# An LSTM layer on one core: block products shared 84 and 84, o scaled on ScalarE, h and o handled by halves, early sums and scales spread

## The chip, the core and the metric

The kernel runs on one core of a Trainium2 chip. A core has TensorE (matrix products into PSUM), VectorE, ScalarE and GpSimd (elementwise work), and queues that move data by DMA; each engine has its own stream of instructions, and they wait for each other by semaphores. The metric is the device time of one execution in microseconds (us). Before: median 680.01 of 3 runs (679.57 to 681.69).

## The reference

An LSTM layer over 128 steps for 32 sequences of width 512, with the layer's input added to its output. All inputs and outputs are fp32; the initial h is a condition vector, the initial c is zero.

```python
xz = einsum('ntd,dk->ntk', x, Wx) + b          # (32, 128, 2048)
def step(carry, xz_t):
    prev_h, prev_c = carry
    ai, af, ao, ag = split(xz_t + prev_h @ Wh, 4, axis=1)
    next_c = sigmoid(af) * prev_c + sigmoid(ai) * tanh(ag)
    next_h = sigmoid(ao) * tanh(next_c)
    return (next_h, next_c), next_h
return x + swapaxes(scan(step, (h0, 0), swapaxes(xz, 0, 1))[1], 0, 1)
```

## The kernel before

**Layout.** The 128 partitions of a gate tensor are 4 slices of the hidden width by 32 sequences; its 512 columns are the gates i, f, o, g, 128 each. Six PSUM buffers `z[0..5]` hold the sums of six steps; step t uses `z[t % 6]`. A product of h with Wh is 4 x 4 matmuls (4 pieces of the contraction, 4 slices), each with 32 columns of weights loaded and 512 columns streamed.

**Precision.** Steps 0 to 6 use fp32 matmuls (`plain_h`). From step 7 on (N32 = 7) each factor is split into two fp16 parts, a high and a low one, with power-of-two scales, and a product is three: hi x hi, hi x lo, lo x hi, so 48 matmuls for h (`h_part`, lines 243 to 254: first the 16 with Wh's high part, in two halves that wait for one half of hT_hi each, then 16 with Wh's low part, then 16 with hT_lo).

**The part of x.** For steps up to 27 (TS = 28) x times Wx is computed step by step, some five steps ahead, from `x_hi` and `x_lo` (48 matmuls of 512 columns; `x_part`). `split_x` makes both on VectorE for two steps at a time. From step 28 on two steps are taken as a pair, and their two rows of the product with Wx as a 2 x 2 block product by Strassen's scheme in Winograd's form: 7 block products, each 24 matmuls of 256 columns (3 terms of hi and lo, 2 pieces, 4 slices), 168 in all for a pair. They fill TensorE while the cell of a step is computed: `even_block` is issued behind the h product of an even step, `odd_block` behind that of an odd one. The block product of row 2 (`b21`) is cut: its terms 0 and 1 (16 matmuls) run in the odd block, its term 2 (8) in the even one, so that the even block has 80 matmuls and the odd one 88. The sums of x are made on VectorE (`x_sums`), the sums of Wx (`t_sum`, eight of them, in place) and their fp16 parts (`t_half` on ScalarE, `t_rest` on VectorE) once in the early steps.

**The cell.** ScalarE waits for the step's products (`z_done`), then does sigmoid of i and f and tanh of g by halves, sigmoid of o whole, and tanh of c by halves when c has been transposed (`gates`, lines 380 to 391). VectorE (`cell`, lines 599 to 628) does f*c, i*g, the add, the 32 x 32 transposes of c by halves, and between them one transpose of the whole o; it waits for that transpose before it goes on. `scaled_h` then makes hT_hi by halves and the fp32 hT with an instruction of two multiplications (tanh(c) times the scale, times o), and hT_lo as the difference. `output` adds x.

**Order.** The order on each engine is written out by hand. Behind a step's cell VectorE and ScalarE have a schedule of early work by step number t:
- ScalarE: t 1 to 4, two pieces each of Wh's high part (128 x 1024); each step up to 21, the seed of the buffer of step t + 6 with the bias; t 5 to 11, means of |x| (`x_mean`, two a step); t 14 to 21, `t_half`.
- VectorE: t 0, the last but one of Wx's low parts; t 1, the first scales (`common_scales(0)`, a row of small instructions each waiting for the one before), `split_x` for step 7, Wx's last low part (`split_lo(0, 7)`), for which TensorE waits ahead of its first fp16 product of x; t 2 to 5, two low parts of Wh each; t 6 to 13, `t_sum`; t 12 and 13, also the second scales; t 15 to 22, `t_rest`; t 20, also the bias of the pairs (`pair_bias`, four instructions in a row). At each even t from 2 to 20, last of all, `split_x` for two steps.

Steps 30 to 119 are a loop of 15 rounds of six steps on each engine; the rest is unrolled.

Of the kernel before, what the change touches and what calls it, by code (L numbers as in the profile page):

```python
# [5 lines left out]
def lstm_residual_kernel(nc: bass.Bass, xT: bass.AP, h0T: bass.AP, wx: bass.AP, wh: bass.AP,  # L6
# [21 lines left out]
    NS = 4  # L28
# [34 lines left out]
    with ExitStack() as ctx:  # L63
# [68 lines left out]
        bias_o_ready = sem("bias_o_ready")  # L132
# [4 lines left out]
        o_ready = sem("o_ready")  # L137
        fc_ready = sem("fc_ready")
# [30 lines left out]
        bias_o = w32[0][:, 2 * W + 3 * H2:2 * W + 3 * H2 + G]  # L169
# [48 lines left out]
        def _(pe):  # L218
# [37 lines left out]
            def block_product(u, part, first, b_hi, b_lo, terms=(0, 1, 2)):  # L256

                for term in terms:
                    a, b = ((xa_hi, b_hi), (xa_hi, b_lo), (xa_lo, b_hi))[term]
                    for i in range(KC // 2):  # L260
                        for j in range(NS):
                            mm = pe.matmul(z[u][j * B:(j + 1) * B, part * H2:(part + 1) * H2],  # L262
                                           a[:, first + i * B:first + (i + 1) * B], b(i, j), start=False, stop=True,
                                           skip_group_check=True)
                return mm
# [109 lines left out]
        def _(act):  # L375
# [3 lines left out]
            def gates(t, u, unscale):  # L379
# [3 lines left out]
                for s in halves:  # L383
# [79 lines left out]
            for t in range(LOOP0 * U):  # L463
# [4 lines left out]
                gates(t, t % U, 1.0 if t < N32 else unscale_reg)  # L468
# [15 lines left out]
                elif t + U < TS:  # L484
                    r = 0 if t + U < NA else 1
                    act.wait_ge(scales_ready, r + 1)
                    seed(t % U, s_both[r])
                if 5 <= t < 12:
                    for n in range(NXA + 2 * (t - 5), min(NXA + 2 * (t - 4), NX)):
                        x_mean(n)  # L490
                if 14 <= t < 22:
                    i, piece = (t - 14) % 4, (t - 14) // 4
                    act.wait_ge(t_summed, 8)
                    t_half(i, piece)
# [7 lines left out]
                else:  # L502
                    if k >= 0:
                        after_odd(k, t % U, first=k == 0)
                    if t + U > TS:
                        if t + U == TS + 1:
                            act.wait_ge(bias_o_ready, 1)
# [3 lines left out]
            with act.Fori(LOOP0, LOOP1) as it:  # L511
                for u in range(U):
                    gates(it * U + u, u, unscale_reg)
# [9 lines left out]
            for t in range(LOOP1 * U, T):  # L523
                gates(t, t % U, unscale_reg)
# [15 lines left out]
        def _(dve):  # L540
# [46 lines left out]
            def split_x(t, n, u, r):  # L587
# [3 lines left out]
                nc.vector.tensor_scalar(x_hi[:, s], src, x_scale[r], None, ALU.mult).then_inc(xs_hi, 1)  # L591
# [4 lines left out]
            def cell(t):  # L596
# [41 lines left out]
            def plain_h(t):  # L638
                dve.wait_ge(tanhc_ready, 2 * t + 2)
                nc.vector.tensor_tensor(hT[:, :], tanhcT[:, :], oT[:, :], ALU.mult).then_inc(hT_ready, 1)  # L640

            def scaled_h(t, r):
                for k, s in enumerate(halves):
                    dve.wait_ge(tanhc_ready, 2 * t + k + 1)
                    nc.vector.scalar_tensor_tensor(out=hT_hi[:, s], in0=tanhcT[:, s], scalar=h_scale[r],  # L645
                                                   in1=oT[:, s], op0=ALU.mult, op1=ALU.mult).then_inc(hi_ready, 1)
                nc.vector.scalar_tensor_tensor(out=hT[:, :], in0=tanhcT[:, :], scalar=h_scale[r], in1=oT[:, :],  # L647
                                               op0=ALU.mult, op1=ALU.mult).then_inc(hT_ready, 1)
# [74 lines left out]
            def pair_bias():  # L723
                link(nc.vector.memset(bias_o[:, 0:H2], 0.0))
                link(nc.vector.tensor_copy(bias_o[:, H2:G], bias_raw[:, 0:H2]))
                link(nc.vector.tensor_tensor(bias_d[:, :], bias_raw[:, H2:G], bias_raw[:, 0:H2], ALU.subtract))
                link(nc.vector.tensor_scalar(bias_d[:, :], bias_d[:, :], s_both[1], None, ALU.mult))
                dve.nop().then_inc(bias_o_ready, 1)
# [16 lines left out]
            for t in range(LOOP0 * U):  # L745
                cell(t)
# [3 lines left out]
                else:  # L750
                    scaled_h(t, r)
# [28 lines left out]
                if t >= 2 and t % C == 0 and t + U < TS:  # L780
                    split_x(t + U, C, t % U, 0 if t + U < NA else 1)
# [5 lines left out]
            with dve.Fori(LOOP0, LOOP1) as it:  # L787
                for u in range(U):
# [3 lines left out]
                    scaled_h(t, 1)  # L792
# [7 lines left out]
            for t in range(LOOP1 * U, T):  # L800
                k = t // C + 2 - Q0
                cell(t)
                scaled_h(t, 1)
                output(t, t // U, t % U, h_unscale[1])
# [44 lines left out]
```

## Time and profile before

| | |
|---|---|
| median of 3 runs | 680.01 us |
| the profiled execution, its span | 679.9 us, 678.1 us |
| busy: TensorE matmul, weight load | 661.4 us (98%), 421.6 us (62%) |
| busy: VectorE, ScalarE | 543.4 us (80%), 360.0 us (53%) |
| granted TensorE clock, mean | 0.998 |
| chain that ended last | TensorE 92%, VectorE 6%, without a wait 1%, ScalarE 1% |

Shares are of the span. A busy time is the sum of the records of an engine's instructions; matmuls overlap, so that the record of one covers a part of the next. The chain is followed back from the last instruction, at each step to what released it. In the timeline of the profile a row can stand for several instructions in a row of the same kind (x16); a bracket behind it gives the engine's idle time just ahead, and what ended it. PE is TensorE's matmuls, PEld its weight loads, DVE is VectorE and ACT is ScalarE; L645 is line 645 of the kernel.

### The profile page before, as it was taken

What the parts mean: (1) busy time and instruction counts of PE and PEld (TensorE: products, weight loads), DVE (VectorE), ACT (ScalarE), POOL (GpSimd) and SP (SyncE); (2) the same over time, 40 slices, a digit from 0 to 9 for tenths busy, and PEclk for the clock granted to TensorE, in tenths of its full rate; (3) what the DMA queues carried; (4) which work ended last, traced back from release to release, by engine and by line L of the source; (5) the groups of instructions that cost most, each with busy time, mean ns of one, the idle gap of its engine ahead of it and who ended that gap; (6) DMA issues with size and microseconds to landing.
All of it is one profiled execution on the core that took longest, in us unless ns stands there. A gap on an engine that the chain in (4) does not pass through costs nothing.

```text
span 678.1 us, 38110 instructions
## 1 busy us (share of the span) xinstructions
PE 661.4 (98%) x15736; PEld 421.6 (62%) x15736; DVE 543.4 (80%) x2328; ACT 360.0 (53%) x1332; POOL 1.8 (0%) x8
## 2 busy tenths in 40 slices
PE   8999999999999999999999999999999999999994
PEld 3333454445676676767767676776767677676762
DVE  4988788888878788887888878788887878888775
ACT  2666774654555455555545555554554555555442
POOL 0000000000000000000000000000000000000000
PEclk9999999999999999999999999999999999999999
DMA  8960000000000000000000000000000000000000
GB/s 352 414 255 17 11 17 11 18 14 15 19 19 13 15 15 12 11 15 15 8 15 15 9 15 15 15 8 15 15 8 15 15 15 8 15 15 8 17 19 16
DMA packets 13152, 26.19 MB, mean 39 GB/s; under 512 B 1456, under 2 KB 9904, under 8 KB 12080
## 3 DMA queue, kind: packets, MB, share of 16 engines
q1 hardware_dynamic: 13104, 25.50, 10.0%
q8 instruction: 36, 0.59, 0.4%
q14 instruction: 12, 0.10, 0.0%
HBM read 17.10 MB, written 8.39 MB: 38 GB/s over the span
## 4 chain that ended last, share of the span: by engine, by line
PE 92%; DVE 6%; issue 1%; ACT 1%; DVEq 0%; ACTq 0%
PE z L221 58%; PE z L262 33%; PE z L310 1%; DVE c L611 1%; DVE wx L666 1%; DVE hT_hi L645 1%; DVE c L600 1%; DVE ig L605 1%; DVE oT L626 0%; ACT ifo L384 0%; DVE x_lo L593 0%; DVE hT L647 0%; DVE y L634 0%; DVE cT L616 0%; ACT tanhcT L391 0%
## 5 line engine op out<-in xcount | busy, mean ns | idle before, releaser
L384 ACT ACTIVATE ifo<-z 128x128 f32<-128x128 f32 x256 | 71.9, 281 | 197.8 <-PE z L221 197.8
L262 PE MATMUL z<-wh,wx 128*32 128x256 f16 x4800 | 148.5, 273 | 0.0
L262 PEld LDWEIGHTS z<-wh,wx 128*32 128x32 f16 x4800 | 129.3, 97 | 12.4
L221 PE MATMUL z<-wh_hi,hT_hi 128*32 128x512 f16 x1936 | 126.2, 380 | 7.7 <-DVE hT_hi L645 7.4
L221 PE MATMUL z<-wh_lo,hT_hi 128*32 128x512 f16 x1936 | 125.7, 379 | 0.0
L221 PE MATMUL z<-wh_hi,hT_lo 128*32 128x512 f16 x1936 | 125.6, 379 | 0.0
L600 DVE TENSOR_TENSOR c<-ifo,c 128x64 f32<-128x64 f32 x256 | 57.6, 225 | 79.9 <-ACT ifo L384 79.9
L391 ACT ACTIVATE tanhcT<-cT 128x64 f32<-128x64 f32 x256 | 65.7, 257 | 98.4 <-DVE cT L616 98.4
L262 PE MATMUL z<-wx_hi,wx 128*32 128x256 f16 x2400 | 109.3, 273 | 0.0
L221 PEld LDWEIGHTS z<-wh_hi,hT_lo 128*32 128x32 f16 x1936 | 52.7, 97 | 51.8
L221 PEld LDWEIGHTS z<-wh_lo,hT_hi 128*32 128x32 f16 x1936 | 52.7, 97 | 51.8
L645 DVE SCALAR_TENSOR_TENSOR hT_hi<-tanhcT,scl,oT 128x64 f16<-128x64 f32 x244 | 67.7, 278 | 15.9
L221 PEld LDWEIGHTS z<-wh_hi,hT_hi 128*32 128x32 f16 x1936 | 43.0, 95 | 55.6 <-DVE hT_hi L645 48.4
L262 PEld LDWEIGHTS z<-wx_hi,wx 128*32 128x32 f16 x2400 | 64.8, 97 | 11.9
L385 ACT ACTIVATE g<-z 128x64 f32<-128x64 f32 x256 | 59.4, 232 | 0.0
L262 PE MATMUL z<-wx_lo,wx 128*32 128x256 f16 x1200 | 59.0, 273 | 0.0
L611 DVE TENSOR_TENSOR c<-c,ig 128x64 f32<-128x64 f32 x256 | 57.8, 226 | 0.3 <-DVE c L600 0.3
L616 DVE STREAM_TRANSPOSE cT<-c 128x64 f32<-128x64 f32 x256 | 56.5, 221 | 0.0
L605 DVE TENSOR_TENSOR ig<-ifo,g 128x64 f32<-128x64 f32 x256 | 56.0, 219 | 0.2 <-issue 0.2
L651 DVE TENSOR_TENSOR hT_lo<-hT,hT_hi 128x128 f16<-128x128 f32 x122 | 35.7, 292 | 13.0 <-DVE hT L647 0.5
L634 DVE SCALAR_TENSOR_TENSOR y<-hT,scl,x_all 128x128 f32<-128x128 f32 x122 | 42.4, 348 | 2.3 <-issue 0.4
L647 DVE SCALAR_TENSOR_TENSOR hT<-tanhcT,scl,oT 128x128 f32<-128x128 f32 x122 | 42.2, 346 | 0.0
(77 smaller groups left out, 735.9 us busy)
## 6 DMA issues: line engine op xcount, KB each, us to landing
out_y<-y SPq DMA_DIRECT2D x64, 128.0 KB, 1.7
x_all<-in_xT SPq DMA_DIRECT2D x15, 512.0 KB, 16.7
wx<-in_wx SPq DMA_DIRECT2D x4, 1024.0 KB, 10.5
wh<-in_wh SPq DMA_DIRECT2D x4, 1024.0 KB, 17.1
x_all<-in_xT SPq DMA_DIRECT2D x1, 320.0 KB, 3.1
bias_raw<-in_bias SPq DMA_DIRECT2D x1, 256.0 KB, 2.8
x_all<-in_xT SPq DMA_DIRECT2D x1, 192.0 KB, 21.6
hT<-in_h0T SPq DMA_DIRECT2D x1, 64.0 KB, 13.3
```

The source lines that it names most:

```text
L221: mm = pe.matmul(z[u][j * B:(j + 1) * B, :], stationary[:, cols + kc * B:cols + (kc + 1) * B], moving[:, kc * W + j * G:kc * W + (j + 1) * ...
L262: mm = pe.matmul(z[u][j * B:(j + 1) * B, part * H2:(part + 1) * H2], a[:, first + i * B:first + (i + 1) * B], b(i, j), start=False, stop=True,
L384: nc.scalar.activation(ifo_if[:, :, s], z_if[:, :, s], ACT.Sigmoid, scale=unscale).then_inc(if_ready, 1)
L385: nc.scalar.activation(g[:, s], z[u][:, 3 * HS + s.start:3 * HS + s.stop], ACT.Tanh, scale=unscale).then_inc(g_ready, 1)
L391: nc.scalar.activation(tanhcT[:, s], cT[:, s], ACT.Tanh).then_inc(tanhc_ready, 1)
L600: nc.vector.tensor_tensor(c[:, s], ifo[:, HS + s.start:HS + s.stop], c[:, s], ALU.mult).then_inc(fc_ready, 1)
L605: nc.vector.tensor_tensor(ig[:, halves[k]], ifo[:, halves[k]], g[:, halves[k]], ALU.mult).then_inc(ig_ready, 1)
L611: nc.vector.tensor_tensor(c[:, halves[k]], c[:, halves[k]], ig[:, halves[k]], ALU.add).then_inc(c_ready, 1)
L616: nc.vector.transpose(cT[:, halves[k]], c[:, halves[k]]).then_inc(cT_ready, 1)
L634: nc.vector.scalar_tensor_tensor(out=y[:, u, :], in0=hT[:, :], scalar=unscale, in1=x_all[:, bass.ds(t * XC, XC)], op0=ALU.mult, op1=ALU.ad ...
L645: nc.vector.scalar_tensor_tensor(out=hT_hi[:, s], in0=tanhcT[:, s], scalar=h_scale[r], in1=oT[:, s], op0=ALU.mult, op1=ALU.mult).then_inc( ...
L647: nc.vector.scalar_tensor_tensor(out=hT[:, :], in0=tanhcT[:, :], scalar=h_scale[r], in1=oT[:, :], op0=ALU.mult, op1=ALU.mult).then_inc(hT_ ...
```

## The change

- The third block product of a pair (`b21`) is cut in the middle: its six groups of four matmuls (a term and a piece) are counted 0 to 5, and the odd block does 0 to 2, the even block 3 to 5. Both blocks then have 84 matmuls.
- From step 6 on ScalarE multiplies o by h's scale behind its sigmoid, in place, waiting for its own sigmoid; VectorE transposes o by halves, one ahead of c's second half and one behind it, and each half of hT_hi waits for its half of o. hT_hi and hT are then plain products of two tensors.
- In the fp32 steps h is made by halves, and TensorE's product with Wh waits for each half.
- The last step makes h without the split.
- x_hi of `split_x` is made on ScalarE (`x_half`), behind the seed of the same step; VectorE's `split_x` waits for it and makes x_lo. It now stands ahead of Wh's low parts, of the sums and of the rests in VectorE's order of a step.
- `t_sum` 6 and 7 move from steps 12 and 13 to 14 and 15; `t_half` and `t_rest` move one step later; the bias of the pairs is cut in two (a new place in the freed `x_abs`, steps 15 and 19).

```diff
--- before.py
+++ after.py
@@ bias_o @@
-        bias_o = w32[0][:, 2 * W + 3 * H2:2 * W + 3 * H2 + G]
+        bias_o = x_abs[:, :].bitcast(fp32)
...
@@ tensor @@
+            def block_product(u, part, first, b_hi, b_lo, begin=0, end=6):
+                for n in range(begin, end):
+                    a, b = ((xa_hi, b_hi), (xa_hi, b_lo), (xa_lo, b_hi))[n // 2]
+                    i = n % 2
...
-                    block_product(2 * o, 0, o * SW + XB, *b21, terms=(2,))
+                    block_product(2 * o, 0, o * SW + XB, *b21, begin=3)
...
-                    block_product(2 * n, 0, n * SW + XB, *b21, terms=(0, 1))
+                    block_product(2 * n, 0, n * SW + XB, *b21, end=3)
...
-                    pe.wait_ge(hT_ready, t)
-                    product(t % U, hT, w32[1], 0, True).then_inc(z_done, 1)
+                    for kc in range(KC):
+                        if kc % 2 == 0:
+                            pe.wait_ge(hT_half if kc == 0 else hT_ready, t)
+                        mm = product_kc(t % U, hT, w32[1], 0, kc, True)
+                    mm.then_inc(z_done, 1)
@@ scalar @@
+                if scale is not None:
+                    act.wait_ge(o_ready, t + 1)
+                    nc.scalar.activation(ifo[:, 2 * HS:3 * HS], ifo[:, 2 * HS:3 * HS], ACT.Copy,
+                                         scale=scale).then_inc(os_ready, 1)
...
+            def x_half(t, n, r):
+                nc.scalar.activation(x_hi[:, t % U * XC:(t % U + n) * XC], x_all[:, t * XC:(t + n) * XC], ACT.Copy,
+                                     scale=x_scale[r]).then_inc(xs_hi, 1)
...
+                if t == 1:
+                    x_half(N32, 1, 0)
+                elif t >= 2 and t % C == 0 and t + U < TS:
+                    x_half(t + U, C, 0 if t + U < NA else 1)
...
-                if 14 <= t < 22:
-                    i, piece = (t - 14) % 4, (t - 14) // 4
+                if 15 <= t < 23:
+                    i, piece = (t - 15) % 4, (t - 15) // 4
                     act.wait_ge(t_summed, 8)
                     t_half(i, piece)
@@ vector @@
-                nc.vector.tensor_scalar(x_hi[:, s], src, x_scale[r], None, ALU.mult).then_inc(xs_hi, 1)
                 dve.wait_ge(xs_hi, split_count(t))
...
-                dve.wait_ge(o_ready, t + 1)
-                nc.vector.transpose(oT[:, :], ifo[:, 2 * HS:3 * HS]).then_inc(oT_ready, 1)
+                if plain:
+                    dve.wait_ge(o_ready, t + 1)
+                else:
+                    dve.wait_ge(os_ready, t - N32 + 2)
+                src = ifo[:, 2 * HS:3 * HS]
+                nc.vector.transpose(oT[:, halves[0]], src[:, halves[0]]).then_inc(oT_ready, 1)
                 turn(1)
-                dve.wait_ge(oT_ready, t + 1)
+                nc.vector.transpose(oT[:, halves[1]], src[:, halves[1]]).then_inc(oT_ready, 1)
...
+            def scaled_h(t):
+                for k, s in enumerate(halves):
+                    dve.wait_ge(tanhc_ready, 2 * t + k + 1)
+                    dve.wait_ge(oT_ready, 2 * t + k + 1)
+                    nc.vector.tensor_tensor(hT_hi[:, s], tanhcT[:, s], oT[:, s], ALU.mult).then_inc(hi_ready, 1)
+                nc.vector.tensor_tensor(hT[:, :], tanhcT[:, :], oT[:, :], ALU.mult).then_inc(hT_ready, 1)
...
+            def pair_bias_change():
+                dve.wait_ge(t_lo_ready, 4)
                 link(nc.vector.tensor_tensor(bias_d[:, :], bias_raw[:, H2:G], bias_raw[:, 0:H2], ALU.subtract))
                 link(nc.vector.tensor_scalar(bias_d[:, :], bias_d[:, :], s_both[1], None, ALU.mult))
...
-                elif t < 6:
+                if t >= 2 and t % C == 0 and t + U < TS:
+                    split_x(t + U, C, t % U, 0 if t + U < NA else 1)
+                if 2 <= t < 6:
                     for p in range(2 * t - 4, 2 * t - 2):
                         split_lo(1, p)
-                elif t < 14:
+                elif 6 <= t < 12:
                     t_sum(t - 6)
-                elif 14 < t < 23:
-                    t_rest(t - 15)
-                    if t == 20:
-                        pair_bias()
-                if t == 12:
+                elif t == 12:
                     x_most(1)
                 elif t == 13:
                     common_scales(1)
-                if t >= 2 and t % C == 0 and t + U < TS:
-                    split_x(t + U, C, t % U, 0 if t + U < NA else 1)
+                elif 14 <= t < 16:
+                    t_sum(t - 8)
+                elif 16 <= t < 24:
+                    t_rest(t - 16)
+                if t == 15:
+                    pair_bias()
+                elif t == 19:
+                    pair_bias_change()
```

## Rows read from the trace of the kernel before

**Rows 1.** The page, chain that ended last: shares of the span by engine.
```profile
PE 92%; DVE 6%; issue 1%; ACT 1%; DVEq 0%; ACTq 0%
```
**Rows 2.** The chain in order of time, mid-span: start us, us, what.
```profile
402.52 2.77 PE z L221 x48
405.30 2.40 PE z L262 x88
407.70 2.59 PE z L221 x48
...
422.35 2.71 PE z L221 x48
```
**Rows 3.** Timeline, an even step: start us, us, engine, line, operation [idle before, releaser].
```profile
400.92 0.31 ACT L387 ACTIVATE ifo<-z 128x128 f32<-128x128 f32 x1
...
401.71 0.26 ACT L391 ACTIVATE tanhcT<-cT 128x64 f32<-128x64 f32 x1 [0.48 <-DVE cT L616]
401.77 0.31 DVE L626 STREAM_TRANSPOSE oT<-ifo 128x128 f32<-128x128 f32 x1
401.99 0.20 DVE L616 STREAM_TRANSPOSE cT<-c 128x64 f32<-128x64 f32 x1
402.12 0.69 DVE L645 SCALAR_TENSOR_TENSOR hT_hi<-tanhcT,scl,oT 128x64 f16<-128x64 f32 x2
...
402.52 0.12 PEld L221 LDWEIGHTS z<-wh_hi,hT_hi 128*32 128x32 f16 x8 [0.29 <-issue]
```
**Rows 4.** Timeline, the odd step behind it.
```profile
407.08 0.69 DVE L645 SCALAR_TENSOR_TENSOR hT_hi<-tanhcT,scl,oT 128x64 f16<-128x64 f32 x2
...
407.41 0.22 PEld L221 LDWEIGHTS z<-wh_hi,hT_hi 128*32 128x32 f16 x8
...
408.49 0.50 ACT L428 ACTIVATE wx<-x_all,scl 128x256 f16 x1
```
**Rows 5.** Timeline, steps 1 and 2: scales, seed, parts of the weights.
```profile
41.91 0.69 ACT L394 ACTIVATE z<-bias_raw,scl 128x512 f32<-128x512 f32 x1 [0.64 <-DVE scl L584]
...
42.50 1.28 DVE L566 SCALAR_TENSOR_TENSOR wx_lo<-wx,scl,wx_hi 128x1024 f16<-128x1024 f32 x1
...
43.89 1.05 PE L221 MATMUL z<-wx_hi,x_hi 128*32 128x512 f16 x16
...
45.85 2.17 ACT L479 ACTIVATE wh_hi<-wh,scl 128x1024 f16<-128x1024 f32 x2
...
49.36 0.49 DVE L593 SCALAR_TENSOR_TENSOR x_lo<-x_all,scl,x_hi 128x256 f16<-128x256 f32 x1
...
50.47 0.23 DVE L600 TENSOR_TENSOR c<-ifo,c 128x64 f32<-128x64 f32 x1 [0.62 <-ACT ifo L384]
```
**Rows 6.** Timeline: TensorE's stops in steps 7, 9, 14 and 21.
```profile
74.34 1.05 PE L221 MATMUL z<-wx_hi,x_hi 128*32 128x512 f16 x16 [0.29 <-DVE x_lo L593]
...
85.45 1.05 PE L221 MATMUL z<-wx_hi,x_hi 128*32 128x512 f16 x16 [0.36 <-DVE x_lo L593]
...
113.42 1.05 PE L221 MATMUL z<-wh_hi,hT_hi 128*32 128x512 f16 x16 [0.78 <-DVE hT_hi L645]
...
150.11 1.05 PE L221 MATMUL z<-wh_hi,hT_hi 128*32 128x512 f16 x16 [1.47 <-DVE hT_hi L645]
```
**Rows 7.** Who waited for whom: total us, times, longest us.
```profile
PEld z L221 <- DVE hT L640: 2.1, 6, 0.5
```
**Rows 8.** Timeline, a mean in step 8, z and y in step 15.
```profile
83.82 1.06 ACT L449 ACTIVATE x_abs<-x_all 128x1024 f16<-128x1024 f32 x1
...
116.25 0.28 ACT L384 ACTIVATE ifo<-z 128x128 f32<-128x128 f32 x1 [1.14 <-PE z L221]
...
119.24 0.34 DVE L634 SCALAR_TENSOR_TENSOR y<-hT,scl,x_all 128x128 f32<-128x128 f32 x1
```
**Rows 9.** Timeline, the last step.
```profile
674.38 0.69 DVE L645 SCALAR_TENSOR_TENSOR hT_hi<-tanhcT,scl,oT 128x64 f16<-128x64 f32 x2
...
675.64 0.34 DVE L634 SCALAR_TENSOR_TENSOR y<-hT,scl,x_all 128x128 f32<-128x128 f32 x1
```

More of the change, by code:

```diff
@@ L131, in lstm_residual_kernel @@
         t_lo_ready = sem("t_lo_ready")
-        bias_o_ready = sem("bias_o_ready")
+        bias_ready = sem("bias_ready")
         seeded = sem("seeded")
@@ L137, in lstm_residual_kernel @@
         o_ready = sem("o_ready")
+        os_ready = sem("os_ready")
+        hT_half = sem("hT_half")
         fc_ready = sem("fc_ready")
@@ L254, in h_part @@
                 product(u, hT_lo, w_hi[1], 0, True).then_inc(z_done, 1)
[L256 to L264, printed above, removed]
+            def block_product(u, part, first, b_hi, b_lo, begin=0, end=6):
+                for n in range(begin, end):
+                    a, b = ((xa_hi, b_hi), (xa_hi, b_lo), (xa_lo, b_hi))[n // 2]
+                    i = n % 2
+                    for j in range(NS):
+                        mm = pe.matmul(z[u][j * B:(j + 1) * B, part * H2:(part + 1) * H2],
+                                       a[:, first + i * B:first + (i + 1) * B], b(i, j), start=False, stop=True,
+                                       skip_group_check=True)
                 return mm
@@ L377, in _, with gates @@
             nc.scalar.activation(warm[:, :], zeros[:, 0:1], ACT.Sigmoid)
-            def gates(t, u, unscale):
+            def gates(t, u, unscale, scale):
                 act.wait_ge(z_done, t + 1)
@@ L467, in _ @@
                     act.reg_load(unscale_reg, z_unscale[1][0:1, :].bitcast(i32))
-                gates(t, t % U, 1.0 if t < N32 else unscale_reg)
+                if t + 1 >= N32:
+                    act.wait_ge(scales_ready, 1 if t + 1 < NA else 2)
+                gates(t, t % U, 1.0 if t < N32 else unscale_reg,
+                      None if t + 1 < N32 else h_scale[0 if t + 1 < NA else 1])
                 act.wait_ge(o_ready, t + 1)
@@ L506, in _ @@
                         if t + U == TS + 1:
-                            act.wait_ge(bias_o_ready, 1)
+                            act.wait_ge(bias_ready, 2)
                         seed_pair(t % U)
@@ L512, in _ @@
                 for u in range(U):
-                    gates(it * U + u, u, unscale_reg)
+                    gates(it * U + u, u, unscale_reg, h_scale[1])
                     act.wait_ge(o_ready, it * U + u + 1)
@@ L523, in _ @@
             for t in range(LOOP1 * U, T):
-                gates(t, t % U, unscale_reg)
+                gates(t, t % U, unscale_reg, h_scale[1] if t + 1 < T else None)
                 act.wait_ge(o_ready, t + 1)
@@ L594, in split_x, with cell @@
                                                op0=ALU.mult, op1=ALU.subtract).then_inc(xs_lo, 1)
-            def cell(t):
+            def cell(t, plain=False):
                 def forget(k):
@@ L638, in plain_h @@
             def plain_h(t):
-                dve.wait_ge(tanhc_ready, 2 * t + 2)
-                nc.vector.tensor_tensor(hT[:, :], tanhcT[:, :], oT[:, :], ALU.mult).then_inc(hT_ready, 1)
-            def scaled_h(t, r):
                 for k, s in enumerate(halves):
                     dve.wait_ge(tanhc_ready, 2 * t + k + 1)
[L645 to L648, printed above, removed]
+                    dve.wait_ge(oT_ready, 2 * t + k + 1)
+                    nc.vector.tensor_tensor(hT[:, s], tanhcT[:, s], oT[:, s],
+                                            ALU.mult).then_inc(hT_half if k == 0 else hT_ready, 1)
+            def scaled_h(t):
+                for k, s in enumerate(halves):
+                    dve.wait_ge(tanhc_ready, 2 * t + k + 1)
+                    dve.wait_ge(oT_ready, 2 * t + k + 1)
+                    nc.vector.tensor_tensor(hT_hi[:, s], tanhcT[:, s], oT[:, s], ALU.mult).then_inc(hi_ready, 1)
+                nc.vector.tensor_tensor(hT[:, :], tanhcT[:, :], oT[:, :], ALU.mult).then_inc(hT_ready, 1)
                 dve.wait_ge(hi_ready, 2 * (t - N32 + 2))
@@ L723, in pair_bias @@
             def pair_bias():
-                link(nc.vector.memset(bias_o[:, 0:H2], 0.0))
-                link(nc.vector.tensor_copy(bias_o[:, H2:G], bias_raw[:, 0:H2]))
+                nc.vector.memset(bias_o[:, 0:H2], 0.0).then_inc(bias_ready, 1)
+                nc.vector.tensor_copy(bias_o[:, H2:G], bias_raw[:, 0:H2]).then_inc(bias_ready, 1)
+            def pair_bias_change():
+                dve.wait_ge(t_lo_ready, 4)
                 link(nc.vector.tensor_tensor(bias_d[:, :], bias_raw[:, H2:G], bias_raw[:, 0:H2], ALU.subtract))
                 link(nc.vector.tensor_scalar(bias_d[:, :], bias_d[:, :], s_both[1], None, ALU.mult))
-                dve.nop().then_inc(bias_o_ready, 1)
             for kc in range(KC):
@@ L745, in _ @@
             for t in range(LOOP0 * U):
-                cell(t)
+                cell(t, t + 1 < N32)
                 r = 0 if t + 1 < NA else 1
@@ L750, in _ @@
                 else:
-                    scaled_h(t, r)
+                    scaled_h(t)
                 k = t // C + 2 - Q0
@@ L791, in _ @@
                     cell(t)
-                    scaled_h(t, 1)
+                    scaled_h(t)
                     output(t, it, u, h_unscale[1])
@@ L801, in _ @@
                 k = t // C + 2 - Q0
-                cell(t)
-                scaled_h(t, 1)
-                output(t, t // U, t % U, h_unscale[1])
+                cell(t, t + 1 == T)
+                if t + 1 < T:
+                    scaled_h(t)
+                else:
+                    plain_h(t)
+                output(t, t // U, t % U, h_unscale[1] if t + 1 < T else 1.0)
                 if t % C == 0 and t // C + 1 < T // C:
```

## The prediction

> **What bounds the kernel now.** I read the chain of waits first. TensorE holds 92% of it [rows 1], so the end is set by how densely TensorE's instructions follow each other, and its 98% busy share is no proof of that: a matmul's record outlasts the issue of its successor, so a short hole between two products doesn't show as idle time. I therefore took the same chain in order of time for three steps from the middle [rows 2]. A step is 48 recurrent products (512 columns) and then the block products (256 columns). After an odd step's 88 block products, the 48 take 2.59 us; after an even step's 80, they take 2.71 (two of three), or 2.77 where the loop begins a new round of six. The excess, 0.12 or 0.18 us, is a hole ahead of them, TensorE waiting for the first half of hT_hi. Block products cost 2.40/88 = 0.0273 us each; so 80 of them last 2.18, and an even step is short of about four to seven products to fill its hole. The odd step has no hole.
>
> How near the other side is stands in the timeline. In the even step hT_hi's first half starts at 402.12 and lasts about 0.28; TensorE's weights load at 402.52 after an idle 0.29 [rows 3]. In the odd step that half starts at 407.08, so ends near 407.36, and the load comes at 407.41, with no idle time before it [rows 4]: odd steps are bound by TensorE, but by hardly 0.1 us.
>
> Ahead of the steady part TensorE stands still at a few places for VectorE [rows 6]: 0.29 us for x_lo in front of step 12's products and again 0.36 at 85.45; 0.78 at 113.4 behind the sums and the second set of scales; 1.47 at 150.1 behind the pair bias. To each idle time comes some 0.17 us that the last record hides (16 products are on record for 1.05 and take 2.59/3 = 0.86 of the engine): together 2.90 + 4 x 0.17 = 3.6 us.
>
> **Even shares.** The odd step gives 4 products to the even one: 84 and 84. Odd: 4 x 0.0273 = 0.109 us less TensorE work, all of it on the path if hT_hi is there in time. The load could come at about 407.36 + 0.05 = 407.41, and the product itself follows a running block one group of four (0.109) behind its load, at 407.52; with four products fewer TensorE would be free for it at 407.52 - 0.11 = 407.41. So the full 0.109 comes out, with no margin. Even: the four products fill 0.109 of the 0.12 hole, at no cost; of the 0.18 at a round's start 0.07 stays. Pairs with both blocks: steps 26 to 123, 49 of them. 49 x 0.109 = 5.3 us, if hT_hi's first half neither comes earlier nor later. Call its shift s: each of the 98 steps then pays s when it is positive, and only about 15 round starts gain when it is negative (the rest are then TensorE's).
>
> **o scaled on ScalarE, transposed by halves.** The scaling runs behind o's sigmoid, which ends at 401.23 [rows 3]. No row shows a copy of 128 columns from SBUF to SBUF: it is bounded by nothing more than the sigmoid's 0.31 and by 0.50, the 256-column copy [rows 3, 4]. I take 0.31, the same width: with 0.05 for each of two semaphores o is ready at 401.64 (401.83 at the upper end), and VectorE doesn't turn it before 401.77. ScalarE is idle until its tanh at 401.71, so the copy hides; at the upper end it would cost 0.06.
> On VectorE the order is now add, o half, c half, o half, hT_hi half. Before: o starts at 401.77, c's second half at 401.99, hT_hi at 402.12, where it waits for o to end (401.77 + 0.31 + 0.05). A 64-column transpose thus takes at most 0.13 of the engine, the 128-column one 0.22. After: 401.77, then 401.90, 402.03, 402.16; tanh ended at 401.97 and is no limit. hT_hi starts 0.03 later but is now a plain product, 0.23 as the 64-column product of c [rows 5] instead of 0.28: it ends near 402.38, s = -0.02 to -0.03. Bounds: -0.1 (the transposes cost nothing and tanh is the limit) to +0.06 (o late, or each transpose 0.04 dearer). c's second half turns 0.09 earlier, and hT_hi's second half, hT and hT_lo are ready 0.1 to 0.2 earlier; TensorE needs them 0.4 us and more after the first half, so that is worth nothing on the path.
> The Trainium skill (VectorE: DVE Perf Modes, section on the TRN2 errata for SBUF-source ops) says that a VectorE instruction pays a fixed cost, 58 cycles, each time, whatever its width, and that many small tiles pay it many times. By that, as an estimate, the second half costs 58/0.96 GHz = 0.06 us, s is 0.00 and the steady part 5.3. The rows say 0.04: two spacings of 0.13 against one of 0.22.
> Round starts with s = -0.025: 15 x 0.025 = 0.4 us. Steady part: 5.3 + 0.4, of which I count 5.5.
>
> **h by halves in fp32, steps 1 to 6.** TensorE may begin on the first half. All six waits on hT sum to 2.1 us in the weight loads [rows 7], most of it the ordinary pause ahead of a load; between 0 and 2.1 I count 0.65 as TensorE's and gone.
>
> **x's high half moved to ScalarE, and in VectorE's order ahead of Wh's low parts.** This is where I expect a loss. In steps 2 and 4 ScalarE makes two Wh pieces (2.17), the seed (0.69) and only then x_hi (0.50) [rows 4, 5]. VectorE, which used to do Wh's low parts meanwhile, now waits for x_hi with two of them (1.28 each) and x_lo queued behind the wait, and behind these the next cell.
> Step 1: seed and x_hi both started at 41.91, Wx's last low part at 42.50, and TensorE's 43.89 hung on that part's end. Now seed 0.6, half 0.31, x_lo 0.3: the part starts 1.2 after the scales instead of 0.59, less 0.2 for the earlier y and scales: +0.45.
> Step 2: ScalarE's x_hi ends near 45.8 + 2.1 + 0.6 + 0.5 = 49.0, x_lo takes 0.45, the two parts 2.4: VectorE is free at 51.85. The next cell began at 50.47, would now begin at 50.92, so is 0.9 late. The cell can be 0.3 late (48 x products, 2.59 us, lie behind z less 0.25; half of h comes about 2.05 behind z, from the distances of rows 3): +0.55.
> Step 4: the same run on both engines, but the step isn't stretched by 0.45 and has lost its own holes of about 0.25: 1.6 late, +1.3.
> Sum +2.3, less the 0.65: 1.65 us lost by step 6. Below: 0, if the wait for x_hi is covered; above: 2.8.
> In steps 8 and 10 ScalarE has x_hi (0.45 of its time) and two means of 1.06 and their reads [rows 8]: it ended just before the next z, so is now 0.25 late, 0.1 of that covered: +0.15 to 0.2 each, 0.35 together.
>
> **Sums and scales spread.** With x_lo ahead of the sums, no sum in the steps of the scales, and the bias cut in two, the four stalls go: -3.6. What is late next: the last sum now lies in step 15, and ScalarE's first t_half waits for it. The sum starts when y was issued, about 3.1 us after z (y came at 119.24, z at 116.25, in step 15 [rows 8]), takes at most 1.28, then t_half about 1.08, as a Wh piece of that width: 5.45, while a step of 92 products of 0.054 lasts 4.97; 0.1 is covered: +0.35. The bias part in step 19 just fits. Early part: 1.65 + 0.35 + 0.35 - 3.6 = -1.25, say -1.15.
>
> **End.** The last step skips the split of h: y started 0.57 after the two hT_hi halves ended (674.38 + 0.69 to 675.64) [rows 9], now 0.05 after a half that ends 0.1 earlier: -0.6. Steps 24, 25 and 124 to 126 are bound by the chain: 5 x 0.025 = -0.15.
>
> **Sum.** 5.5 + 1.15 + 0.6 + 0.15 = 7.4 us. The profiled execution took 679.9, span 678.1 and 1.8 around it; its time is 0.1 below the median of 680.01, so the same holds for both: 672.5.
>
> **Rivals.**
> *hT_hi's first half a little late* (each of the two later transposes 0.03 dearer than the 0.13, s = +0.03): 49 x (0.109 - 0.06) = 2.4 in the steady part instead of 5.5, 0.3 less elsewhere: 676. For it: three transposes in a row appear nowhere in the trace. Against it: 0.13 is an upper bound, set by a wait. 0.15.
> *Odd steps bound by the chain already*: the load at 407.41 comes exactly when hT_hi allows it. If the next product needs 0.1 behind its load in any case, four products fewer buy nothing: 679.9 - 1.9 = 678. Against it: in the even step the product starts with its load. 0.12.
> *The early wait costs more* (the blocked VectorE also delays what steps 3 and 5 feed, and stalls come back as new ones): early +1.3 instead of -1.15: 675. 0.10.
> *Slower: o late.* If the copy takes 0.50 and the transposes 0.06 more, s = 0.12 in every step: 49 x (0.24 - 0.109) = +6.4, less 1.9: 684.4. It decides from s = 0.074, where 49 x (2s - 0.109) = 1.9. Against it: 0.13 us of margin ahead of 401.77 and the 0.31 of the same width. 0.07.
>
> **Numbers.** My forecast has 0.56, and by itself lies between 669.5 (no early loss) and 674.5. The range to 677.5 takes in the first and the third rival. A measurement tells 0.3% (2 us) from no change. Faster by more: 0.56 + 0.15 + 0.10 + a little of the 678 case = 0.84; within 0.3%: 0.09; slower: 0.07.
>
> **What would show it.** Right: 84 and 84 block products, all 48-product pieces near 2.6, both steps near 4.88 us (before, 4.89 or 4.96 and 4.99); hT_hi's first half at the same distance from z; none of the four stops of [rows 6]; new waits of VectorE for ScalarE's x_hi and TensorE's idle time before steps 4 and 6. Wrong: 48-product pieces of 2.7 in both steps, that is s > 0, or VectorE not blocked in steps 2 and 4.

## The result: 671.5 us, and the profile after

The changed kernel took 671.5 us (median of 4 runs, 671.12 to 673.82), the kernel before, in turn with it on the same chip, 680.85: ratio 0.9864, 95% interval 0.9825 to 0.9904. Further runs gave 671.95 and 0.9874 [0.9853, 0.9894]. The forecast was 672.5.

The chain in order of time, mid-span, of the changed kernel (start us, us, what), against [rows 2]:
```profile
398.00 2.29 PE z L266 x84
400.29 2.64 PE z L224 x48
402.93 2.29 PE z L266 x84
405.22 2.59 PE z L224 x48
407.81 2.29 PE z L266 x84
410.10 2.59 PE z L224 x48
412.69 2.29 PE z L266 x84
```
All steps but those at the start of a round of six are alike: 2.59 + 2.29 = 4.88 us. Only the 48-product piece at a round's start has a hole (2.64, before 2.77).

The cell of a step in a second profile of the same kernel (timeline; [rows 3, 4] show before's). The step's z is ready for ScalarE at 288.37; here and below, a time behind z is counted from the start of ScalarE's first sigmoid of the step.
```profile
288.90 0.31 ACT L394 ACTIVATE ifo<-z 128x128 f32<-128x128 f32 x1
...
289.25 0.40 ACT L398 ACTIVATE ifo<-ifo,scl 128x128 f32<-128x128 f32 x1
...
289.75 0.24 DVE L652 STREAM_TRANSPOSE oT<-ifo 128x64 f32<-128x64 f32 x1
289.91 0.20 DVE L638 STREAM_TRANSPOSE cT<-c 128x64 f32<-128x64 f32 x1
290.04 0.20 DVE L654 STREAM_TRANSPOSE oT<-ifo 128x64 f32<-128x64 f32 x1
...
290.16 0.50 DVE L675 TENSOR_TENSOR hT_hi<-tanhcT,oT 128x64 f16<-128x64 f32 x2
...
290.40 0.15 PEld L224 LDWEIGHTS z<-wh_hi,hT_hi 128*32 128x32 f16 x8
```
The scaling of o ends at 289.65, VectorE reaches it at 289.75; the three transposes stand 0.16 and 0.13 apart; hT_hi follows 0.12 behind the last, and TensorE loads its weights without having waited. Over 70 steps of the loop the first half of hT_hi ends 1.98 us behind z (median), before 2.01.

The executions are compared by stages, from the starts of ScalarE's first sigmoid in steps 0, 6, 26 and 124 (us; the second profile of the changed kernel; differences are of the unrounded times):

| stage | before | after | difference | predicted |
|---|---|---|---|---|
| to the first z | 30.26 | 29.57 | -0.68 | 0 |
| steps 0 to 5 | 38.68 | 40.75 | +2.06 | +1.65 |
| steps 6 to 25 | 103.70 | 100.53 | -3.17 | -2.9 |
| steps 26 to 123 | 485.20 | 479.52 | -5.67 | -5.5 |
| to the end of the span | 20.27 | 19.58 | -0.69 | -0.7 |
| span | 678.11 | 669.96 | -8.15 | -7.4 |

The first row is the loads of x and of the weights: over all profiles of this study it lies between 28.9 and 32.6, whatever the kernel. It is one part of what spreads the runs; the granted clock at the end of the program is another (see the filled gaps below). The changed kernel's first profile (span 672.0) has 30.65 there and 41.87 in steps 0 to 5, as a part of Wx came late (VectorE's maximum of that part waits 1.73 us for the load, in the second profile 0.17); its other stages are the same within 0.1. So steps 0 to 5 take some 1.1 us more in an execution with such a late load: shares alone, below, has before's code there and took 39.74, with a wait of 1.59.

### The profile page after: what moved, and what is told of

Its sections match the earlier page's. It is cut to its first block, busy times and chain, and to the rows that moved or that the text cites. A ratio compares the mean times of both kernels' runs of the same rounds, so it can differ in the third digit from the quotient of the medians.

```text
span 672.0 us, 38500 instructions
## 1 busy us (share of the span) xinstructions
PE 654.9 (97%) x15736; PEld 425.7 (63%) x15736; DVE 521.3 (78%) x2449; ACT 416.0 (62%) x1464; POOL 1.9 (0%) x8
## 4 chain that ended last, share of the span: by engine, by line
PE 87%; DVE 8%; DMA 2%; ACT 2%; issue 1%; SPq 0%; POOL 0%; ACTq 0%; DVEq 0%
PE z L224 53%; PE z L266 33%; DMA wx<-in_wx 2%; DVE wx_lo L589 1%; DVE c L633 1%; DVE wx_hi L769 1%; DVE wh_lo L589 1%; ACT wh_hi L498 1%; DVE ig L627 1%; DVE c L622 1%; ACT ifo L391 0%; DVE wx_magn L762 0%; DVE cT L638 0%; DVE oT L652 0%; ACT z L405 0%
## 5 line engine op out<-in xcount | busy, mean ns | idle before, releaser
L266 PEld LDWEIGHTS z<-wh,wx 128*32 128x32 f16 x4800 | 131.1, 97 | 10.7
L266 PE MATMUL z<-wx_hi,wx 128*32 128x256 f16 x2400 | 112.1, 273 | 0.0
L266 PEld LDWEIGHTS z<-wx_hi,wx 128*32 128x32 f16 x2400 | 66.3, 97 | 10.9
L266 PE MATMUL z<-wx_lo,wx 128*32 128x256 f16 x1200 | 68.3, 273 | 0.0
L675 DVE TENSOR_TENSOR hT_hi<-tanhcT,oT 128x64 f16<-128x64 f32 x242 | 49.3, 204 | 10.9
L398 ACT ACTIVATE ifo<-ifo,scl 128x128 f32<-128x128 f32 x121 | 48.6, 402 | 3.9
```

Source lines behind the costliest of these rows:

```text
L398: nc.scalar.activation(ifo[:, 2 * HS:3 * HS], ifo[:, 2 * HS:3 * HS], ACT.Copy, scale=scale).then_inc(os_ready, 1)
L675: nc.vector.tensor_tensor(hT_hi[:, s], tanhcT[:, s], oT[:, s], ALU.mult).then_inc(hi_ready, 1)
```

## The experiments

**Each part alone.** Four kernels, timed together. *Shares alone*: before with blocks of 84 and 84.
```diff
-block_product(2 * o, 0, o * SW + XB, *b21, terms=(2,))    # even; odd: terms=(0, 1)
+block_product(2 * o, 0, o * SW + XB, *b21, begin=3)       # even; odd: end=3
```


> The kernel before with the even shares alone (84 and 84 block products, nothing else). My theory: odd steps are bound by TensorE and fall from 4.99 to about 4.88 us; even steps are bound by hT_hi and stay at 4.89 (4.96 at a round's start), their hole shrinking from 0.12 to about 0.01 (0.18 to 0.07). 49 x 0.109 = 5.3 us, so 5.0 to 5.3 us faster than before. Rival (odd steps bound by the chain already): four products fewer buy nothing there and the time stays within 1 us of before.

676.42 us, ratio 0.9929 [0.9912, 0.9945]. Steps 26 to 123 took 480.24, 4.96 less, 5.3 predicted. Even steps stayed at 4.89 and round starts at 4.96, as expected; odd steps fell from 4.992 to 4.890, by 0.102 and not 0.109, so that both kinds now take the 4.89 of before's even step.

*o alone*: before with o scaled on ScalarE, transposed by halves, plain products for h.

> The kernel before with o scaled on ScalarE, transposed by halves, and plain products for hT_hi and hT; shares and early order as before. My theory: hT_hi's first half ends 0.03 us earlier after z; only the even steps (and steps 24, 25, 124 to 126) are bound by it, so their holes of 0.12 and 0.18 become 0.09 and 0.15: 49 x 0.03 = 1.5 us faster, odd steps unchanged at 4.99. Rival (the chain is what bounds both kinds of step): odd steps fall too, 3 us. Rival (o late): the even steps get longer and the kernel slower by 1 us or more.

678.49, ratio 0.9971 [0.9951, 0.999]. Steps 26 to 123: 483.94, 1.26 less; odd steps are at 4.99 still, even ones at 4.86 instead of 4.89. TensorE sets the odd step, so only even ones gain.

*Early part alone*: before with x_hi on ScalarE, the new order of sums, rests and bias; fp32 h whole as before.

> The kernel before with the early part of the change alone: x_hi on ScalarE and ahead of Wh's low parts, sums, scales and pair bias spread; no even shares, o and h as before. My theory: the four stops of steps 7, 9, 14 and 21 go (3.6 us), but VectorE waits for ScalarE's x_hi in steps 1, 2 and 4 and TensorE stands still ahead of h in steps 4 and 6 and of x in step 2, 2.3 to 2.6 us together, and 0.6 more is lost in steps 8 to 16: between 0.2 and 1.5 us faster than before. Rival (the early wait costs nothing because ScalarE is done by then): 3 us faster. Rival (it costs more than it brings): slower by 1 us or more.

681.91, ratio 1.0008 [0.9994, 1.0022]: no gain, a miss. The four stops of [rows 6] are gone, but steps 0 to 5 took 42.20, 3.5 more than before, and steps 6 to 25 2.44 less: +1.08 together. Most of the rest of this execution's excess is its tail (see the last section).

*All but the even shares*: the changed kernel with 80 and 88.

> The changed kernel with the shares back at 80 and 88. My theory: odd steps go back to 4.99 us; even steps are bound by hT_hi, which is 0.03 earlier than before, so 4.86 (4.93 at a round's start). A pair then takes 0.08 to 0.11 more than in the changed kernel: 4 to 5 us slower than it, so 4 to 4.5 us faster than before. Rival (shares and o add up): 5.3 us slower than the changed kernel.

677.21, ratio 0.994 [0.9923, 0.9958]. Steps 26 to 123: 484.05; odd 4.99, even 4.86. Shares are worth 4.5 with the new cell, 5.0 with the old one: the two edits share the even step's hole.

**Where the early loss comes from, and what the halves of o do.** Four kernels, timed together; the first is the changed kernel again.

> The changed kernel unaltered, as the reference of the three runs beside it and for a profile of an execution in which the loads of Wx's later chunks are not late. Expected: 671.1 to 671.9 us. In such an execution first z at about 30.3 us, z of step 6 40.7 us behind it as in the kernel with blocks of 80 and 88 (before: 38.7), holes of TensorE in steps 2, 3 and 5 alone of 0.9 to 1.3, 0.6 and 1.3 us, each behind VectorE's wait for x_hi.

671.95, as said. Who waited for whom in its first 75 us (us in total, times, longest), and the run of events in step 2:
```profile
DVE x_lo L615 <- ACT x_hi L449: 6.2, 3, 2.5
```
```profile
48.13 0.49 ACT L449 ACTIVATE x_hi<-x_all,scl 128x256 f16<-128x256 f32 x1
48.66 0.48 DVE L615 SCALAR_TENSOR_TENSOR x_lo<-x_all,scl,x_hi 128x256 f16<-128x256 f32 x1 [2.54 <-ACT x_hi L449]
49.06 2.47 DVE L589 SCALAR_TENSOR_TENSOR wh_lo<-wh,scl,wh_hi 128x1024 f16<-128x1024 f32 x2
...
51.45 0.22 DVE L622 TENSOR_TENSOR c<-ifo,c 128x64 f32<-128x64 f32 x1
...
53.16 3.64 PE L224 MATMUL z<-wh,hT 128*32 128x512 f32 x32 [0.37 <-DVE hT L668]
```
VectorE stands for 2.54 us ahead of x_lo, then makes two low parts, and the next cell, whose gates ScalarE began at 50.27, starts at 51.45. Step 4 repeats it.

*Low parts first*: VectorE makes x_lo behind them again.
```diff
-                if t >= 2 and t % C == 0 and t + U < TS:
-                    split_x(t + U, C, t % U, 0 if t + U < NA else 1)
                 if 2 <= t < 6:
                     for p in range(2 * t - 4, 2 * t - 2):
                         split_lo(1, p)
+                (split_x here, in step 1 too)
```


> VectorE makes Wx's last and Wh's eight low parts ahead of x_lo again, as before the change; x_hi stays on ScalarE. Theory (the early loss is VectorE standing blocked for x_hi with the low parts and the next cell queued behind it): the waits for x_hi in steps 2 and 4 and the holes of steps 2, 3 and 5 go, z of step 6 comes 1.5 to 2.5 us earlier, the whole 669 to 670, 1.7 to 2.4 us less than the changed kernel. Rival (the loss comes from ScalarE, which now has x_hi on top of two Wh pieces and the seed, so its own next gates are late whatever VectorE's order): the holes stay, 671 to 672. Second rival: x_lo is now last in the step and its consumers wait again as before (stops of 0.3 to 0.5 us in steps 7 and 9): about 0.8 of the gain comes back, 670 to 670.5.

670.46, ratio 0.9848 [0.9827, 0.987]. VectorE's wait for x_hi and its work in step 2:
```profile
DVE x_lo L615 <- ACT x_hi L449: 0.2, 1, 0.2
```
```profile
46.17 2.48 DVE L589 SCALAR_TENSOR_TENSOR wh_lo<-wh,scl,wh_hi 128x1024 f16<-128x1024 f32 x2
...
48.80 0.48 DVE L615 SCALAR_TENSOR_TENSOR x_lo<-x_all,scl,x_hi 128x256 f16<-128x256 f32 x1
...
49.97 0.23 DVE L622 TENSOR_TENSOR c<-ifo,c 128x64 f32<-128x64 f32 x1 [0.69 <-ACT ifo L391]
```
The low parts fill the time until x_hi, and the cell waits for ScalarE. Steps 0 to 5 took 37.92, 2.83 less than the changed kernel and 0.76 less than before; steps 6 to 25 stayed at 100.54. So the loss was the order on VectorE; ScalarE's added work costs nothing in steps 0 to 5, and none of the four stops came back. The median moved by only 1.5, less than the stage; the five runs spread over 2.2 us.

*o whole*: the changed kernel, o transposed in one piece ahead of c's second half.
```diff
-                nc.vector.transpose(oT[:, halves[0]], src[:, halves[0]]).then_inc(oT_ready, 1)
+                nc.vector.transpose(oT[:, :], src).then_inc(oT_ready, 2)    # from step 6 on
                 turn(1)
-                nc.vector.transpose(oT[:, halves[1]], src[:, halves[1]]).then_inc(oT_ready, 1)
```


> From step 7 on VectorE transposes o whole, ahead of c's second half, with ScalarE's scaling, even shares and all else as changed. My theory now: the gain of the cell is the cheaper hT_hi product (no scale) and not the halves: the whole transposition gives hT_hi's first half within 0.03 us of where halves give it, and TensorE sets the step in either case: 671 to 672, steps of 4.88 us. Rival (the prediction's account, that halves let hT_hi start behind a 64-column transposition instead of a 128-column one, worth 0.05 to 0.1 us here): hT_hi's first half 0.05 to 0.1 us later, both kinds of step bound by the chain, 49 x 2 x (0.05 to 0.1 less a slack of 0.025) = 2.5 to 7 us more, 674 to 678.

680.39, ratio 0.9996 [0.9978, 1.0015]: my theory fell. Its cell (z at 297.00):
```profile
297.88 0.40 ACT L398 ACTIVATE ifo<-ifo,scl 128x128 f32<-128x128 f32 x1
...
298.43 0.31 DVE L657 STREAM_TRANSPOSE oT<-ifo 128x128 f32<-128x128 f32 x1
...
298.66 0.20 DVE L638 STREAM_TRANSPOSE cT<-c 128x64 f32<-128x64 f32 x1
...
298.84 0.57 DVE L679 TENSOR_TENSOR hT_hi<-tanhcT,oT 128x64 f16<-128x64 f32 x2
...
299.12 0.12 PEld L224 LDWEIGHTS z<-wh_hi,hT_hi 128*32 128x32 f16 x8 [0.17 <-DVE hT_hi L679]
```
hT_hi's first half ends 2.065 behind z (median of 70 steps), 0.084 later than with halves; 0.04 of it is that the whole transposition starts at 1.42 instead of 1.38, for which I have no cause, 0.04 the product's record (0.225 instead of 0.184). TensorE waits in both kinds of step, 4.95 us each (median): 485.60 in steps 26 to 123, 6.1 more. Its steps 0 to 25 took 0.6 more, and its profiled execution reached the first z 1.6 later.

*o late*: a copy of one column ahead of o's scaling.
```diff
+                    nc.scalar.activation(warm[:, :], bias_raw[:, 0:1], ACT.Copy).then_inc(spared, 1)
                     nc.scalar.activation(ifo[:, 2 * HS:3 * HS], ifo[:, 2 * HS:3 * HS], ACT.Copy,
                                          scale=scale).then_inc(os_ready, 1)
```


> ScalarE makes an additional copy of one column between o's sigmoid and o's scaling, about 0.2 us, from step 6 on, to test the rival that o comes late. Theory (the scaled o is ready only 0.05 us ahead of VectorE's first transposition of it, so the prediction's 0.13 of margin was mostly eaten by the copy's 0.40 us): hT_hi's first half comes 0.1 to 0.2 us later, every step from 26 to 124 is bound by the chain, 98 x (0.1 to 0.2 less a slack of 0.025) = 7 to 17 us more, 679 to 689, so slower than or equal to the kernel before. Rival (ScalarE has more to spare than that, since VectorE has other work to do first): under 2 us more, 671 to 673.

682.54, ratio 1.0028 [1.0013, 1.0043]. Its cell (z at 295.69):
```profile
296.66 0.20 ACT L401 ACTIVATE warm<-bias_raw 128x1 f32<-128x1 f32 x1
296.77 0.39 ACT L402 ACTIVATE ifo<-ifo,scl 128x128 f32<-128x128 f32 x1
...
297.19 0.25 DVE L656 STREAM_TRANSPOSE oT<-ifo 128x64 f32<-128x64 f32 x1
...
297.61 0.50 DVE L679 TENSOR_TENSOR hT_hi<-tanhcT,oT 128x64 f16<-128x64 f32 x2
297.85 0.12 PEld L225 LDWEIGHTS z<-wh_hi,hT_hi 128*32 128x32 f16 x8 [0.19 <-DVE hT_hi L679]
```
The scaling begins 1.07 behind z instead of 0.88. Of these 0.19, 0.11 reach the transposition (1.49 instead of 1.38), so about 0.08 us of margin was left; hT_hi's first half ends 0.116 later, and a step lasts 4.975 to 4.979, 0.095 more, all of them bound by the chain. That is the rival "o late" made on purpose, with s = 0.09 where the rival had 0.12, and it came out slower, as the rival forecast.

**Which of the two o edits.** *Halves alone*: the changed kernel without the scaling on ScalarE; hT_hi and hT are made with two multiplications again.
```diff
-                    act.wait_ge(o_ready, t + 1)
-                    nc.scalar.activation(ifo[:, 2 * HS:3 * HS], ..., scale=scale).then_inc(os_ready, 1)
...
-                    nc.vector.tensor_tensor(hT_hi[:, s], tanhcT[:, s], oT[:, s], ALU.mult)
+                    nc.vector.scalar_tensor_tensor(out=hT_hi[:, s], in0=tanhcT[:, s], scalar=h_scale[r],
+                                                   in1=oT[:, s], op0=ALU.mult, op1=ALU.mult)
```


> As changed, but o isn't scaled on ScalarE: VectorE transposes the unscaled o by halves as soon as the sigmoid and the add of c are done, and makes hT_hi and hT with the instruction of two multiplications, as before; the wait for the scales on ScalarE goes too. It parts the two edits to o: whole transposition of the scaled o cost 8 us, so what is the scaling worth by itself? Theory (with halves VectorE reaches o at about 1.33 us behind z whether it is scaled or not, 0.05 us earlier than the scaled o lets it; the dearer product gives these 0.05 back; TensorE sets the step): hT_hi's first half at the same distance from z within 0.03, steps of 4.88 to 4.90, 671 to 673: ScalarE's scaling buys nothing. Rival (the product of two tensors is what makes hT_hi early enough): hT_hi's first half 0.05 or more later, steps of 4.92 and more, 674 to 677.

677.28, ratio 0.995 [0.9932, 0.9968]: the rival holds. The chain in order of time:
```profile
408.48 2.29 PE z L266 x84
410.77 2.63 PE z L224 x48
413.39 2.29 PE z L266 x84
415.69 2.63 PE z L224 x48
```
The transposes start where they did, hT_hi too (1.80 behind z), but its first half takes 0.245 instead of 0.184 and ends 0.06 later: both kinds of step 4.92, steps 26 to 123 483.66, 4.1 more. With even shares, steps 26 to 123 take 480.24 with the old cell, 483.66 with the halves alone, 485.60 with the scaling alone (o whole), and 479.52 with both: each edit alone makes the steady part 3.4 or 5.4 us slower, the two together 0.7 faster.

**A better version.** Low parts first, ScalarE's wait for the scales only ahead of the first step of each set, and sums 6 and 7 in steps 12 and 14:
```diff
-                if t + 1 >= N32:
+                if t + 1 in (N32, NA):
                     act.wait_ge(scales_ready, 1 if t + 1 < NA else 2)
```


> Three edits on the changed kernel: the low parts ahead of x_lo again; ScalarE waits for the scales only ahead of the first step that uses a new set, not in each of the unrolled ones; sums 6 and 7 both before step 14's end, so that the first t_half no longer waits in step 15. Theory: the first edit gives the same 2.5 to 2.8 us up to step 6 as it gave alone; unrolled steps 24 to 28, which the chain bounds, go from 4.93 to 4.89, since an additional wait ahead of ScalarE's first sigmoid was what lengthened them (0.2 us together); step 15's 5.38 goes to about 5.0 (0.35 us). 668.3 to 669.8 in all. Rival for the unrolled steps: the 4.93 come from the scaling of o, which is late there too: they stay at 4.93. Rival for step 15: the sum moved into step 14 makes step 14 as much longer (5.35 instead of 5.0), so nothing is gained by it.

669.45, ratio 0.9838 [0.9819, 0.9856]; again, beside the next kernel, 668.67 and 0.9831 [0.9812, 0.985]. Steps 0 to 5 37.92; step 15 4.96 instead of 5.38, step 14 no longer; steps 26 to 28 4.88 instead of 4.93. One step became longer: step 125 takes 5.24 instead of 4.94, as ScalarE's first sigmoid of step 126 starts 0.42 us behind the end of the last matmul's record instead of 0.12. All three profiles of this version show it, and none shows why.

> The version with the three edits again, as the reference of the run beside it: 668.5 to 670.5 us, single runs up to 673, some of them with the lower granted clock in the last product (its 48 matmuls then last 4.5 instead of 2.8 us).

Both profiles of it show a lower clock at the end. Stretches of the first (length; busy us and records of TensorE, weight loads, VectorE, ScalarE, GpSimd; granted clock; DMA share and GB/s):
```profile
655.00:661.00 6.00, 2.96 (x56) 1.19 (x48) 3.38 (x20) 2.49 (x12) 0.00 (x0) 1.00 0.07 23
661.00:666.50 5.50, 4.39 (x48) 1.57 (x48) 1.85 (x10) 0.65 (x4) 0.00 (x0) 0.69 0.00 1
```
*Filled gaps*: the same with spare block products behind the products of steps 124 to 126, their results unused.
```diff
+                if T - 4 <= t < T - 1:
+                    for n in range((1, 4, 6)[t - T + 4]):
+                        block_product((t - 2) % U, 0, 0, *b11, end=3)
```


> The same with spare block products (12, 48 and 72 matmuls of 256 columns, 0.33, 1.31 and 1.96 us, their results used by nothing) behind the products of the last three steps but one, where TensorE otherwise stands idle for 0.6, 1.6 and 2.4 us. Theory (in some executions the granted clock falls in these idle times, and the last product is then done at about half the speed, 1.6 us more): with the gaps filled the clock stays at 1.00 in every execution, the runs above 671 go, and the median comes down by 0.4 to 1.2 us: 668 to 669.3. Rival (what spreads the runs is the time of the first loads, 29.3 to 32.6 us to the first z, and the clock is rarely hit): median and spread as in the run beside it, within 0.4 us. Second rival: the spare products hold up the recurrent ones, 0.3 us or more slower.

668.06, ratio 0.9827 [0.9809, 0.9846]. Stretches of its profile, then of the run beside it:
```profile
655.00:666.00 11.00, 6.18 (x148) 3.62 (x140) 4.86 (x28) 3.12 (x15) 0.00 (x0) 1.00 0.09 27
```
```profile
655.00:666.00 11.00, 5.14 (x64) 1.73 (x52) 4.86 (x28) 3.13 (x15) 0.00 (x0) 0.80 0.04 13
```
The clock stays at 1.00, and from z of step 124 to the end it is 19.87 instead of 21.55; but the medians differ by 0.6, which five runs each don't tell from nothing.
How often the clock falls can be estimated from the mean clock that each run has on record. In the four profiles in which it fell in the last product the mean is 0.994 to 0.996, in the ten others 0.997 to 1.000. By that mark, an indirect one, it fell in 29 of the 62 runs of the kernel before that were timed beside the experiments (median 682.2, the other 33 679.6), in 1 of 10 of the changed kernel, in 3 of 11 of the better version and in none of the 5 with the gaps filled. So the medians contain it as well; the table of stages, from two profiles without it, does not. Why the kernel before has it so often is open.

## Why the prediction was right, point by point

**The sum** (7.4, 672.5): 671.5 measured. The two profiles differ by 8.15, of which 0.68 is the time to the first z, which the change does not touch. The mechanism of each term was as described; several sizes were not, and what they got wrong partly cancels.

**Even shares** (5.3): 4.96 alone. The term is right but for 0.007 a step: an odd step gave up 0.102 of the 0.109. The rival "odd steps chain-bound" is out, as with the shares alone odd steps fell from 4.99 to 4.89.

**s = -0.025**: hT_hi's first half ends 1.981 behind z, against 2.006 and 2.009 in the profiles of before and of shares alone, which have the old cell. So s is right, but two of its terms were not, and that their errors cancel is luck. hT_hi starts 0.06 later than before, not 0.03 (1.797 against 1.736 behind z), since the transposes stand 0.16 and 0.13 apart, not 0.13 twice; and its product is 0.086 cheaper (0.184 against 0.270), not 0.05. The copy takes 0.401 to 0.408 us in all its 121 cases, not 0.31; of the 0.13 of margin about 0.08 were there.
The 0.06 is to be seen by itself where only the halves differ: hT_hi starts 1.799 behind z with halves alone and 1.738 with shares alone.
The Trainium skill (VectorE: DVE Perf Modes, section on the TRN2 errata) says that each VectorE instruction pays a fixed cost of 58 cycles whatever its width, an estimated 0.06 us for the added half; the difference between these two runs, 0.061, agrees, and where the prediction preferred 0.04 from the rows, the Trainium skill was nearer. The s of 0.00 that it gave with that rule failed by the product's cost alone.

**Slower, o late**: 0.07 was given to it, deciding at s = 0.074. The run with o made late has s = 2.097 - 2.006 = 0.09; the rival's own formula gives 49 x (0.18 - 0.109) - 1.9 = +1.6 us for it, and it came out at +1.8 (682.54 to 680.7). With o scaled but whole s is +0.06, and the median shows no gain (680.39).

**h by halves in fp32** (-0.65): with the low parts first steps 0 to 5 are 0.76 below before; without the halves of h and o (early part alone) they are 1.4 above the changed kernel's. As far as these runs part it, the term was too small, by 0.1 in the one order and by 0.8 in the other.

**x_hi on ScalarE** (+2.3 less 0.65): +2.06 net. The waits for x_hi, the two low parts behind them and the late cell came as described. The order itself cost 2.83 with h by halves (taken back by low parts first) and 3.5 without (early part alone), not 2.3; the larger worth of the halves hides a part of that, and 0.4 is left. Counted from z to the next z, the time is lost in steps 2 (+0.65 against before), 3 (+0.35) and 5 (+1.16), where TensorE now stands idle for 0.75, 0.37 and 1.11 us.

**Sums and scales** (-3.6, and +0.35 twice): the stops are gone. Steps 6 to 25 gained 3.17 for 2.9 predicted, but the early part alone brings only 2.44 of it there, and o alone 0.63, of which the forecast had 0.05 (steps 24 and 25). Step 15 is 5.38, 0.41 over 4.97, with its cause as stated. The rows:
```profile
118.85 1.22 DVE L694 TENSOR_TENSOR wx<-wx 128x1024 f32<-128x1024 f32 x1
...
120.11 1.15 ACT L455 ACTIVATE wh<-wx,scl 128x1024 f16<-128x1024 f32 x1 [1.71 <-DVE wx L694]
...
121.16 0.26 ACT L391 ACTIVATE ifo<-z 128x128 f32<-128x128 f32 x1
```
ScalarE waits 1.71 us for the last sum, makes t_half and so comes late to the gates of step 16. Steps 8 and 10 are 0.22 over, of which the next steps give 0.05 back: 0.33 together, 0.35 predicted.

**Missed**: the added wait for the scales ahead of ScalarE's first sigmoid. In steps 26 to 28, which the chain bounds, a step takes 4.93, with it moved out 4.88: 0.05 each. The sigmoid starts 0.123 us behind the end of the last matmul's record there, with the wait moved out 0.052, as in the kernel before. Step 120, the first behind the loop, takes 5.05 instead of 4.89: VectorE turns c's second half 0.14 later there, for which no run shows a cause. And steps 8 and 20 of before had holes of 0.2 and 0.27 of their own that vanished with the new order; they make up for the larger early loss.

**End** (-0.7): -0.69. All of it is the last step, 4.74 us from its z to the end instead of 5.47 (-0.73); steps 124 to 126, of which 0.075 was expected, gained nothing (step 126 takes 5.04 instead of 4.96).

## What to carry to other kernels

When two streams alternate, compare both kinds of step: work moved from the one that is full into the other's hole is worth its whole length, but only as long as the operand that both wait for isn't later; here 0.06 us a step on that operand is the whole gain. Two edits to one chain can each be a loss without the other: try them apart before either is credited or dropped. A moved producer moves the wait as well: put long independent work ahead of the instruction that waits, not behind it.

## What the runs showed of the hardware

- A ScalarE copy of 128 columns from SBUF to SBUF with a scale from a tile took 0.402 us, the sigmoid of the same width out of PSUM 0.31, a copy of 256 columns 0.50.
- The same 64-column product on VectorE has a record of 0.184 us behind o's second half and 0.225 behind c's.
- One more semaphore wait ahead of ScalarE's first instruction of the chain made it start 0.07 us later, though the semaphore had long been there, and cost 0.05 us a step.
- TensorE's granted clock fell in the last product in some executions, behind an idle time of 2.56 us in the one shown above and of 2.18 with the early part alone, though the changed kernel had 2.27 there, o alone even 2.53, and both kept 1.00: the length of that idle time alone does not decide it. 16 matmuls then have a record of 1.8 to 1.9 us instead of 1.05: the lower of the two levels, 1.2 instead of 2.4 GHz. It cost about 1.6 us (step 126 took 6.64 instead of 5.04), and it is 1.7 of the 2.0 us by which the early part alone ended later, in a place where its code was as before.
